# Experts' second weights in nine quarter places, first weights loaded by halves

## The edit

The w2 buffers become nine places of one quarter (1 MiB) each, and quarter q of expert e goes to place (4e + q) mod 9. A place is therefore free when quarter q-1 of expert e-2 has been used (for q = 0: quarter 3 of expert e-3). Two more signals are given inside the up and down products, after half of each, and SyncE loads on them: a half of w1 on each of `up_half` and `up`, one quarter of w2 at once, one on `down_half` and two on `down`. Two scratch tiles (`hsq`, `hrot`) move so that the ninth place can lie over them.

```diff
+        w2_ninth = sb("w2_ninth", [P, CT4, D], f32, ring)
...
-        w2b = ((w2_first[:, 0:CT4, :], w2_first[:, CT4:, :], w2_q2[:, :, :], w2_q3[:, :, :]),
-               tuple(w2_second[:, q * CT4:(q + 1) * CT4, :] for q in range(KT)))
+        w2_places = ([w2_first[:, 0:CT4, :], w2_first[:, CT4:, :], w2_q2[:, :, :], w2_q3[:, :, :]]
+                     + [w2_second[:, q * CT4:(q + 1) * CT4, :] for q in range(KT)] + [w2_ninth[:, :, :]])
+
+        def down_place(e, q):
+            return w2_places[(KT * e + q) % len(w2_places)]
...
+            def up_weights(e, half):
+                ks = slice(half * KT // 2, (half + 1) * KT // 2)
+                sp.dma_start(w1b[e % 2][:, ks, :], w1[e, :, ks, :]).then_inc(es[f"w1_in{e % 2}{half}"], 16)
+
+            def down_weights(e, q):
+                sp.dma_start(down_place(e, q), w2[e, :, q * CT4:(q + 1) * CT4, :]).then_inc(es[f"w2_in{e % 2}{q // 2}"], 16)
...
             for e in range(2, E):
                 end = sp.value_load(tab[0:1, e - 2:e - 1], min_val=1, max_val=TMAX)
+                sp.wait_ge(es[f"w2_in{e % 2}0"], e // 2 * 2 * 16)
+                down_weights(e, 0)
+                sp.wait_ge(es["up_half"], end)
+                up_weights(e, 0)
+                sp.wait_ge(es["up"], end)
+                up_weights(e, 1)
                 sp.wait_ge(es["hup"], end)
                 if e + 2 < E:
                     if e >= 4:
                         sp.wait_ge(es[f"b_in{e % 2}"], CT4 * 16)
                     up_biases(e + 2, f"b_in{e % 2}")
-                up_weights(e)
+                sp.wait_ge(es["down_half"], end)
+                down_weights(e, 1)
                 sp.wait_ge(es["down"], end)
-                down_weights(e)
+                down_weights(e, 2)
+                down_weights(e, 3)
...
                             i = pe.matmul(ps[j * TB:(j + 1) * TB, 4, :], xe[:, k, :], w1v[:, k, j], start=(k == 0), stop=(k == KT - 1))
+                        if k == 1:
+                            i.then_inc(es["up_half"], 1)
                     i.then_inc(es["up"], 1)
...
-                            i = pe.matmul(ps[j * TB:(j + 1) * TB, 6, :], hT[:, f * TB:(f + 1) * TB], w2b[e % 2][q][:, j, :], start=(q == 0), stop=(q == KT - 1))
+                            i = pe.matmul(ps[j * TB:(j + 1) * TB, 6, :], hT[:, f * TB:(f + 1) * TB], down_place(e, q)[:, j, :], start=(q == 0), stop=(q == KT - 1))
+                        if q == 1:
+                            i.then_inc(es["down_half"], 1)
                     i.then_inc(es["down"], 1)
```

More of the change, by code:

```diff
@@ L293, in perceiver @@
         bproj = sb("bproj", [P, D], f32, mid)
+        hsq = sb("hsq", [P, 2 * D], f32, mid)
+        hrot = sb("hrot", [P, 2 * D], f32, mid)
         gains = sb("gains", [P, 2, HD], f32, mid)
@@ L303, in perceiver @@
         omu = sb("omu", [P, 2, KT], f32, mid)
-        hsq = sb("hsq", [P, 2 * D], f32, mid)
-        hrot = sb("hrot", [P, 2 * D], f32, mid)
         rope_g = sb("rope_g", [P, 2, 2, HD // 2], f32, mid)
@@ L522, in up_biases @@
                     sp.dma_start(b1r[j * TB:(j + 1) * TB, e % 4, :], a["b1_rows"][e, j].rearrange("(o n) -> o n", o=1).partition_broadcast(TB)).then_inc(es[done], 16)
-            up_weights(0)
-            down_weights(0)
+            for half in (0, 1):
+                up_weights(0, half)
+            for q in range(KT):
+                down_weights(0, q)
             sp.wait_ge(ms["y_pe"], 2 * per["y_pe"])
-            up_weights(1)
+            for half in (0, 1):
+                up_weights(1, half)
             for e in range(4):
@@ L532, in _ @@
             sp.wait_ge(es["gather"], 2 + KT)
-            down_weights(1)
+            for q in range(KT):
+                down_weights(1, q)
             sp.wait_ge(es["table"], 1)
```

## The program it belongs to

```python
gate_probs = softmax(x @ gate_w.T); expert_idx = argmax(gate_probs)      # 512 tokens, 8 experts
for e in range(8):
    ye = relu(x @ w1[e] + b1[e]) @ w2[e] + b2[e]                          # w1[e]: 512x2048, w2[e]: 2048x512
    out = out + where(expert_idx == e, ye * expert_w, 0.0)
```

## Baseline

| | |
|---|---|
| median of three runs | 1850.41 us |
| profiled execution | 1852.23 us, span 1850.5 us |
| TensorE (PE) busy | 1758.3 us, 95% |
| granted TensorE clock, mean | 0.99 |
| experts' loop in the span | 1625.05 to 1841.7 us |
| TensorE's waits for `w_second`, 1500 to 1851 us | L2145: 9.9 us in 4; L2128: 2.7 us in 1 |
| bytes moved, 1500 to 1851 us | 71.07 MB, mean 202 GB/s |

### One profiled run, no edit

The page is one execution under the profiler, slowest core; times in us unless marked ns, Lnnn a source line. Parts: engine busy times, 40 slices in busy tenths (PEclk is TensorE's granted clock), DMA queues, the critical chain, the costliest instruction groups (busy, mean ns, idle before and its releaser), DMA issues.

```text
span 1850.5 us, 29505 instructions
## 1 busy us (share of the span) xinstructions
PE 1758.3 (95%) x12083; PEld 1202.8 (65%) x12083; DVE 881.2 (48%) x2054; ACT 814.3 (44%) x1428; POOL 92.6 (5%) x58
## 2 busy tenths in 40 slices
PE   6999999999999999899999999999999998798998
PEld 2577778687777764547767776876777655543343
DVE  6566466555646457741154137117314647521223
ACT  2135543643643445733276348327534828411111
POOL 0000000000000011000100210120020000100000
PEclk9999999999999999999999999999999999899999
DMA  4121112022012304001100100110013050359950
GB/s 155 46 92 51 43 50 97 1 92 94 4 47 91 126 24 160 1 23 68 46 1 25 46 24 2 46 46 2 24 46 114 2 192 15 126 216 385 390 212 23
DMA packets 63565, 150.31 MB, mean 81 GB/s; under 512 B 5072, under 2 KB 5072, under 8 KB 59344
## 3 DMA queue, kind: packets, MB, share of 16 engines
q1 hardware_dynamic: 63440, 148.57, 22.2%
HBM read 146.46 MB, written 2.10 MB: 80 GB/s over the span
## 4 chain that ended last, share of the span: by engine, by line
PE 74%; ACT 12%; DVE 6%; DMA 4%; DVEq 1%; issue 1%; SPq 1%; POOL 0%; ACTq 0%
PE ps L1579 8%; PE ps L2000 5%; PE ps L2145 4%; PE ps L1723 3%; PE ps L1951 3%; PE ps L2128 3%; PE ps L1953 3%; PE ps L1978 3%; PE ps L1952 3%; ACT SM L926 3%; PE ps L1695 3%; PE ps L1979 3%; PE ps L1980 3%; PE ps L1991 3%; PE ps L2015 3%; PE ps L1671 3%
## 5 line engine op out<-in xcount | busy, mean ns | idle before, releaser
L1437 DVE TENSOR_SCALAR_CACHE_REDUCE SM<-ps 128x512 f32<-128x512 f32 x256 | 164.7, 685 | 232.3 <-PE ps L1991 232.1
L2000 PEld LDWEIGHTS ps<-ident,SM 128*128 128x128 f32 x1024 | 110.4, 140 | 56.4 <-issue 31.7
L2000 PE MATMUL ps<-ident,SM 128*128 128x128 f32 x1024 | 131.7, 278 | 9.9 <-ACT SM L933 8.5
L926 ACT ACTIVATE SM<-SM,nb 128x2048 f32<-128x2048 f32 x64 | 128.4, 2011 | 0.0
L933 ACT ACTIVATE SM<-ps 128x512 f32<-128x512 f32 x176 | 94.5, 601 | 47.4 <-PE ps L2000 47.1
L921 ACT ACTIVATE V<-ps 128x512 f32<-128x512 f32 x64 | 38.2, 597 | 149.3 <-PE ps L1980 148.5
L1146 DVE CUSTOM_DVE_ANT_0 SM<-ps,mbias 128x512 f32<-128x512 f32 x128 | 83.5, 687 | 39.9 <-PE ps L1695 39.1
L1108 DVE SCALAR_TENSOR_TENSOR z<-ps,xrs,cK 128x512 f32<-128x512 f32 x64 | 48.0, 750 | 97.6 <-PE ps L1641 97.3
L718 ACT ACTIVATE SM<-ps 128x512 f32<-128x512 f32 (+1 forms) x128 | 58.0, 517 | 82.7 <-PE ps L1705 82.7
L689 ACT ACTIVATE ksq<-z 128x512 f32<-128x512 f32 x64 | 40.2, 628 | 113.6 <-DVE kss L1112 82.0
L916 ACT ACTIVATE KTs<-ps 128x512 f32<-128x512 f32 x64 | 38.3, 599 | 115.7 <-PE ps L1953 115.7
(11 more groups left out here) (349 smaller groups left out, 3885.3 us busy)
## 6 DMA issues: line engine op xcount, KB each, us to landing
rowx<-in_ctx SPq DMA_DIRECT2D x16, 1024.0 KB, 7.5
w_first<-in_L_ffn_w SPq DMA_DIRECT2D x8, 2048.0 KB, 14.5
w_second<-in_L_ffn_w SPq DMA_DIRECT2D x8, 2048.0 KB, 12.5
w_second<-in_L_ffn_w SPq DMA_DIRECT2D x16, 1024.0 KB, 14.5
xTa<-ctx_t SPq DMA_DIRECT2D x8, 1024.0 KB, 5.2
xT_o<-ctx_t SPq DMA_DIRECT2D x8, 1024.0 KB, 5.1
xT<-ctx_t SPq DMA_DIRECT2D x8, 1024.0 KB, 5.1
xT_odd<-ctx_t SPq DMA_DIRECT2D x8, 1024.0 KB, 5.1
```

What stands on the lines that cost most here:

```text
L926: act.activation(row, row, ACT.Exp, scale=HD ** -0.5, bias=nb1[:, g % 2, h:h + 1], accum_out=rs1[:, g * X1.hpg + h:g * X1.hpg + h + 1]).th ...
L1437: dve.tensor_scalar(SM1[:, X1.half(b, g), h, c * X1.CHUNK:(c + 1) * X1.CHUNK], bank(h), 1.0, None, ALU.mult, ALU.max, accum_out=pm[:, h, c ...
L2000: m = pe.transpose(ps[:, turning(b, n), j * P:(j + 1) * P], SM1[:, X1.half(b, g), h, (4 * q + j) * P:(4 * q + j + 1) * P], ident[:, :])
```

## Expected

TensorE bounds the kernel where weights are present, weight transfers elsewhere. Terms of 4.1, 2.7 and 1.5 us sum to 8.3 us, leaving some 6 us of waiting; 1841.5 us was expected, range 1835.0 to 1846.5.

## Measured

About level: a run takes 0.38% less time than it did.

The changed kernel takes 1844.61 us, the median of seven runs (1842.45 to 1849.75), against 1851.89 us for the kernel before in seven runs of the same session. The ratio is 0.9962, with a 95% interval of 0.9948 to 0.9975: about 7 us less. The profiled execution took 1845.93 us with a span of 1844.2 us, 6.3 us less than the span before.

The account below looks back on a forecast made before the run.

Parts of the forecast that it names:

- its sum: Transfers ahead of expert 5's last quarter: 4.1, 2.7 and 1.5 us add to 8.3 us, landing near 1734.6.
- Where the bound lies: Experts' loop: TensorE bound where weights are there, else transfers; 16.3 us lost in eight blocks, at experts 3 and 5.
- The quarter moved into idle time, 2.7 us: Before the stream: expert 2's first quarter moves ahead of its first weights into idle transfer time, gaining 2.7 us.
- the closed pause, 1.5 us: Before expert 5's first weights: queueing each next expert's first quarter with no wait closes a pause, gaining 1.5 us.
- The earlier start, 4.1 us: Stream's start: expert 2's first weights begin after half the up product, near 1646.1 instead of 1650.2, gaining 4.1 us.
- Rival, that the earlier transfers only share the rate with those needed first: Experts 3 and 5: last quarters land no earlier, extra queueing adds a microsecond, 1851.5 us; no separate chance given.

## Review

### Why the prediction was right on the time and missed two terms of its sum

The main cause of the outcome is that the last quarter of expert 5's second weights lands earlier, counted from the start of the experts' loop: 112.2 us instead of 117.9 us, so 5.6 us. The transfers are one saturated stream at about 385 to 440 GB/s from expert 2's weights to expert 5's, TensorE waits for its end, and after expert 5 no load is late. With the loads on signals undone and the ninth place kept the landing was 115.5 us; with the ninth place left out and the signals kept it was 115.8 us. So each part gives some of it, by one trace each. The total times do not show this for the signals: the ninth place alone has the ratio of the whole change, 0.9962, while the signals alone have 0.9984.

- **Where the bound lies: right.** The prediction said that TensorE waits for weights at experts 3 and 5, and that expert 5's landing decides. Eight blocks took 92.4 us before, 85.5 us changed, and 76.1 us would be the undisturbed time; what is left of the loss sits at the same two experts. The prediction's words that a five-block expert comes after expert 5 are wrong: expert 5 itself has the five blocks, and they cover the loads that follow, as it concluded.
- **The time: in the range, with luck.** It was 1844.6 us where 1841.5 us was predicted with a range of 1835 to 1846.5 us; the gain was 7.3 us between medians of one session, where 8.9 us was predicted from a time before of 1850.4 us. The sum itself gave 8.3 us, all of it in the landing, which would be 1842.1 us; nothing was named for the other 0.6 us. The landing gave 5.6 us. TensorE's clock, a term that the sum did not have, made up part of what it lacked.
- **The quarter moved into idle time, 2.7 us, and the closed pause, 1.5 us: together 4.2 us, measured 2.3 to 2.75 us.** The ninth place without any of the new signals brought the landing forward by 2.3 us; with the half signal of the down product, and only the loads inside the up product undone, by 2.75 us. No run has one of the two terms without the other. The quarter's share fits its transfer time, as 1 MiB at 388 GB/s is 2.7 us, so the term that failed is the pause. It was read from two slices of 353 and 356 GB/s before expert 5's first weights. They are mostly dips in the rate, two different ones, and such a dip comes with each load of biases. The third dip before had fine slices of 217 and 392 GB/s and the second 281 and 357; the difference of their sums, 29 GB/s over 2.5 us, is about 0.2 us at 388 GB/s. The engines' busy share says at most 0.5 us, as one slice of 2.5 us is between 80% and 90% busy there. Both are estimates. Without any load of biases in the loop there is no dip at all, none of the slices after the second being below 375 GB/s, and the landing came at 105.5 us.
- **The earlier start, 4.1 us: mis-sized, 2.9 us.** The first weights are indeed issued 4.2 us earlier after the loop's start (20.98 instead of 25.19 us). Undoing this part alone moved the landing from 112.2 to 115.1 us. The prediction overlooked that expert 4's biases were loaded ahead of the stream before, and are now loaded inside it. Leaving out that one load brought the landing forward by 0.7 us. The loss fits deeper dips: what the slices lack to 388 GB/s comes to some 4.2 us of transfer time in the changed kernel and 2.6 us with this part undone. What makes them deeper stays open.
- **A term that the sum did not have, 1.3 us of gain.** The landing moved by 5.6 us and the eight blocks by 6.95 us. Before, the granted clock fell in both waits: sixteen records of the down product took 3.46 and 3.23 us after them instead of 1.92 us. In the changed kernel it fell only in the first (3.59 us, then 1.92 us after expert 5's landing). The up product right after expert 5's landing took 3.43 us instead of 3.83 us, a further 0.4 us outside the eight blocks. Why the clock fell in some of the waits and not in others stays open, so this gain was luck.
- **Rival, that the earlier transfers only share the rate with those needed first: refuted.** Expert 5's landing would not have moved, and it moved by 5.6 us. Nor do the transfers queued behind it take from it: with expert 6's loads held back until expert 5's had landed the landing was 111.9 us, 0.3 us from the changed kernel's.

### What to carry to other kernels

Where an engine waits for the end of a saturated stream of loads, add up what starts the stream and all bytes ahead of the piece it waits for; a further buffer is worth about one piece's transfer time if it fills idle time before the stream (here 2.3 to 2.75 us), and an earlier signal its lead, less what it adds to the stream behind it (here 2.9 of 4.2 us). A low slice in the rate should be tied to a transfer by name before it is called a pause. When total times scatter by more than the effect, measure from the start of the loop concerned.

### What the runs showed of the hardware

Small loads of biases in a stream of 1 and 2 MiB transfers cost more than their bytes. In the changed kernel's slices of 1674 to 1694 us, half a microsecond each, the rate falls to 205 to 344 GB/s for some 4 us, from a mean of 418 GB/s before the dip to about 387 GB/s behind it. The engines' busy share, the upper line, stays at 90% or more in those eight slices, so they were slow and not idle:

```profile
DMA  9989999999899999999999999999999999999999
GB/s 393 459 360 475 426 377 459 393 442 475 344 459 393 393 365 283 217 205 283 344 344 291 324 385 389 389 381 385 389 385 389 385 385 393 389 385 381 389 385 467
```

Four such loads of 0.26 MB cost 6.7 us together; which property of them causes the dip was not tried.

The granted clock fell in some waits of a few microseconds. Windows of the kernel before, around the end of the two waits (the columns are the length and the busy time of each engine, the granted TensorE clock as a share of full speed, the share and the rate of DMA):

```profile
1697.00:1702.30 5.30, 3.49 (x20) 1.01 (x24) 0.00 (x0) 0.00 (x0) 0.00 (x0) 0.69 1.01 381
...
1741.00:1746.30 5.30, 3.35 (x20) 0.99 (x24) 0.08 (x1) 0.00 (x0) 0.00 (x0) 0.73 1.02 417
```

and of the changed kernel:

```profile
1693.00:1697.30 4.30, 3.65 (x20) 1.01 (x24) 0.02 (x1) 0.00 (x0) 0.00 (x0) 0.60 1.03 415
...
1736.00:1740.80 4.80, 2.08 (x24) 0.68 (x24) 0.00 (x0) 0.00 (x0) 0.00 (x0) 1.00 1.06 404
```

A mean of 0.60 to 0.73 is a window partly at 1.2 GHz and partly at 2.4 GHz; in the shorter stretch of 1698.9 to 1702.2 us of the kernel before the mean is 0.52. The last wait, 2.7 us long, left the clock full, and one of 2.0 us ahead of the third window did not, so the length of the last wait alone does not decide it here. The Trainium skill ("TensorE: Matmul & The Clock Gate", What's actually happening) says that the gate passes either half or all of the pulses, by how busy TensorE has been. The trace fits these two levels, with the 0.52 after the wait and 1.00 in undisturbed windows; the slowed records last up to 1061 ns where the median is 592 ns.
